# Reordering TensorE's work around the updates of a fused LoRA feed-forward kernel

## The chip, the cores and the metric

The kernel runs on one NeuronCore of a Trainium2 chip. The metric is device time in microseconds (us), median of the runs; lower is better. Three runs of the kernel before the change gave 234.1, 232.58 and 235.53 us. A separate profiled execution took 235.85 us; its trace spans 234.1 us from the first to the last instruction.

## The reference

For each of 8 batches, x is 512 tokens by 2048 features, all float32. With A, B the adapter of that batch (rank 16, one of 8, chosen by an id):

```python
Bx   = einsum('bni,bri->bnr', x, B[ids])          # 16 numbers per token
c    = einsum('bnr,bor->bno', Bx, A[ids])          # back to 2048 features
base = einsum('bsi,oi->bso', c, W_org)             # 2048 x 2048 weight
q    = einsum('bi,ki->bk', c.mean(axis=1), Wq)
coef = softmax(q @ lora_keys.T / sqrt(128))        # 8 experts
h    = einsum('bsi,eir->bser', c, lora_down)       # rank 64 each
y    = x + base + einsum('be,bser,ero->bso', coef, h, lora_up)
```

Everything behind Bx is linear in 16 numbers per token, apart from the softmax over 8 scores per batch. So y = x + Bx times a matrix M of 16 x 2048 for each batch, where M is a picked piece of A W plus a weighted sum of (A down) up.

## The kernel before, in words

**Setup (to about 97 us).** SyncE's queue loads the adapters, down and Wq, W in 8 transfers, up in 2, and the first x. TensorE multiplies all 8 adapters by W (`w_chunk`, L230) into four banks of PSUM, which become `p_sb`. Batch 0's own small products stand between these.

**The loop over batches.** x lies transposed, features on partitions, as 16 chunks of 128 features by 512 tokens; a half of a batch, "x(b,0)" or "x(b,1)", is 8 chunks, 2 MB and one transfer; a quarter is 4 chunks. SBUF holds four batches (`SLOTS`); the result is added in place and stored from there, in halves "y(b,0)" and "y(b,1)" of 2 MB, for batches 0 and 7 in four pieces of 1 MB. For a batch b+1, TensorE does, in this order of need:

- `bx(b+1, q)`, q = 0..3 (L266): the quarter's part of Bx. Quarters 0 and 1 wait for x(b+1,0), quarters 2 and 3 for x(b+1,1).
- `add_quarters` (L273) after ScalarE has copied bx_ps to xq; ScalarE then makes xr and a sum (L383, L386).
- `pick_m` (L286): the A W part of M, into m_ps.
- `scores` (L277), then VectorE's `score_max` (L434), ScalarE's `exponentials` (L390), VectorE's `scale_g` (L439, L444).
- `delta` k = 0..3 (L295): the experts' part of M, added in m_ps. ScalarE copies M to m_sb (`copy_m`, L395).
- `updates(b+1, i)`, i = 0..3 (L310): M times Bx for quarter i, in two pairs of PSUM banks. VectorE adds each pair into x in place (`add_update`, L454, 8 per batch). There are three pairs, so TensorE can be at most three pairs ahead of VectorE.

**What sets the order.** Each engine runs a program written out by hand, in order, with semaphore waits. TensorE interleaves the small steps of b+1 and b+2 with `updates(b, ...)` as the loop at the end of its program says. VectorE's order is that of its own loop. SyncE's program at the end alternates: it waits for the adds of half number n and issues its store, then waits until the store of half n-1 has landed and issues the load of the x half that takes its place (L204 to L208). All of these transfers go through one queue, and its program is the same in both kernels. The last load, x(7,1), is issued right ahead of the store y(4,1), and behind it stand only stores.

Of the kernel before, what the change touches and what calls it, by code (L numbers as in the profile page):

```python
# [14 lines left out]
def lora_ffn(nc, x, ids, ids_rep, a_tab, b_tab, w_gq, w_main, up, consts, y):  # L15
    NB, XH, _, HC, S = x.shape
# [23 lines left out]
    with ctx:  # L40
# [173 lines left out]
        def _(pe):  # L214
# [65 lines left out]
            def pick_m(b, first, end):  # L280
                for j in range(OJ):
                    if first and b > 0 and j == 0:
                        pe.wait_ge(m_copied, b)
                    if b == 0:
                        pe.wait_ge((p_act, p_dve)[j % 2], j // 2 + 1)
                    mm = nc.tensor.matmul(m_ps[TILE * j:TILE * j + R, :], pick[:, b, :],  # L286
                                          p_sb[:, j * S:(j + 1) * S], start=first, stop=end)
                if end:
                    mm.then_inc(m_mm, 1)
# [56 lines left out]
            w_chunk(14)  # L346
            delta(0, 3, False, False)
            w_chunk(15)
            bx(1, 0)
            pick_m(0, False, True)  # L350
            bx(1, 1)

            for b in range(NB):
                updates(b, 0)
                if b == 0:
                    bx(1, 2)
                    bx(1, 3)
                if b + 1 < NB:
                    add_quarters(b + 1)
                    pick_m(b + 1, True, False)  # L360
                    scores(b + 1)
                updates(b, 1)
                if b + 2 < NB:
                    bx(b + 2, 0)
                    bx(b + 2, 1)
                updates(b, 2)
                if b + 1 < NB:
                    for k in range(KE):
                        delta(b + 1, k, False, k == KE - 1)
                updates(b, 3)  # L370
                if b + 2 < NB:
                    bx(b + 2, 2)
                    bx(b + 2, 3)

        @block.scalar
        def _(act):
            def quarters(b):
                act.wait_ge(bx_mm, b + 1)
                nc.scalar.copy(xq[:, :], bx_ps[:, :]).then_inc(xq_done, 1)  # L379

            def x_rows(b):
                act.wait_ge(x_mm, b + 1)
                nc.scalar.activation(xr[:, b % 2, :], bx_ps[:, :], ACT.Copy,  # L383
                                     accum_out=x_sum[:, :]).then_inc(xr_done, 1)
                act.wait_ge(xr_done, b + 1)
                nc.scalar.mul(sum_wide[:, :], ones[:, :], x_sum[0:R, :]).then_inc(wide_done, 1)  # L386

            def exponentials(b):
                act.wait_ge(max_done, b + 1)
                nc.scalar.activation(sexp[:, :], bx_ps[:, 0:E], ACT.Exp, bias=neg_max[:, :],  # L390
                                     accum_out=ssum[:, :]).then_inc(exp_done, 1)

            def copy_m(b):
                act.wait_ge(m_mm, b + 1)
                nc.scalar.copy(m_sb[:, b % 2, :], m_ps[:, :]).then_inc(m_copied, 1)  # L395

            act.dma_start(consts_sb[:, :], consts).then_inc(const_in, 16)
            act.dma_start(ids_i[:, :], ids_rep).then_inc(ids_in, 16)
            _, adapter = nc.values_load_multi_w_load_instructions(
                ids[0:1, 0:NB], engines=[mybir.EngineType.Activation], min_val=0, max_val=NA - 1)  # L400
            for b in range(NB):
                act.dma_start(b_sb[:, b, 0:C * R],
                              b_tab[bass.ds(adapter[b], 1), :, :, :].rearrange("a p c r -> (a p) (c r)")
                              ).then_inc(b_in[b], 16)

            act.wait_ge(gq_used, C)
            nc.scalar.copy(g_sb[:, :], g_ps).then_inc(g_copied, 1)
            act.wait_ge(gt_mm, 1)
            nc.scalar.copy(gt[:, :, :].rearrange("p k m -> p (k m)"), g_ps).then_inc(gt_copied, 1)
            act.wait_ge(ka_mm, 1)  # L410
            nc.scalar.mul(ka[:, :, :].rearrange("r b e -> r (b e)"), q_ps[0:R, 0:NB * E],
                          SCORE_SCALE).then_inc(ka_copied, 1)
            quarters(0)
            act.wait_ge(ones_set, 1)
            x_rows(0)
            exponentials(0)
            for j in (0, 2):
                act.wait_ge(p_mm, j + 1)
                nc.scalar.copy(p_sb[:, j * S:(j + 1) * S], y_ps[:, j * S:(j + 1) * S]).then_inc(p_act, 1)
            copy_m(0)  # L420
            quarters(1)
            for b in range(NB):
                if b + 1 < NB:
                    x_rows(b + 1)
                    exponentials(b + 1)
                    copy_m(b + 1)
                if b + 2 < NB:
                    quarters(b + 2)

        @block.vector  # L430
        def _(dve):
            def score_max(b):
                dve.wait_ge(scores_mm, b + 1)
                nc.vector.tensor_reduce(neg_max[:, :], bx_ps[:, 0:E], AX.X, ALU.max,  # L434
                                        negate=True).then_inc(max_done, 1)

            def scale_g(b):
                dve.wait_ge(exp_done, b + 1)
                nc.vector.reciprocal(srec[:, :], ssum[:, :]).then_inc(rec_done, 1)  # L439
                dve.wait_ge(rec_done, b + 1)  # L440
                se = sexp[:, :].rearrange("p (k h) -> p k h", h=2)
                for h in range(2):
                    half = slice(h * P // 2, (h + 1) * P // 2)
                    nc.vector.scalar_tensor_tensor(g_scaled[half, :, :], gt[half, :, b * R:(b + 1) * R],  # L444
                                                   srec[half, :],
                                                   se[half, :, h].unsqueeze(2).broadcast_to([P // 2, KE, R]),
                                                   ALU.mult, ALU.mult).then_inc(g_scaled_done, 1)

            def add_update(b, i, h):
                n = (b * XP + i) * 2 + h  # L450
                dve.wait_ge(y_mm, n + 1)
                pair = n % PAIRS * 2 * S
                at = chunks(b, i * XC + 2 * h, 2)
                nc.vector.tensor_tensor(at, y_ps[:, pair:pair + 2 * S], at, ALU.add).then_inc(y_added, 1)  # L454

            nc.vector.memset(xq[:, :], 0.0).then_inc(zeros_set, 1)  # L456
            nc.vector.memset(ones[:, :], 1.0).then_inc(ones_set, 1)
            nc.vector.memset(b_sb[:, :, C * R:BW], 0.0).then_inc(pad_set, 1)
            dve.wait_ge(ids_in, 16)
            nc.vector.tensor_copy(ids_f[:, :], ids_i[:, :]).then_inc(ids_cast, 1)  # L460
            dve.wait_ge(const_in, 16)
            dve.wait_ge(ids_cast, 1)
            nc.vector.scalar_tensor_tensor(pick[:, :, :], ids_f[:, :].unsqueeze(2).broadcast_to([P, NB, R]),
                                           adapter_sb, row_sb.unsqueeze(1).broadcast_to([P, NB, R]),
                                           ALU.is_equal, ALU.mult).then_inc(pick_set, 1)
            dve.wait_ge(gq_used, C)
            nc.vector.tensor_copy(q_sb[:, :], q_ps[:, 0:K]).then_inc(q_copied, 1)  # L467
            dve.wait_ge(wat_mm, 1)
            nc.vector.tensor_copy(wat[:, :], q_ps[:, 0:NB * R]).then_inc(wat_copied, 1)
            score_max(0)  # L470
            dve.wait_ge(gt_copied, 1)
            scale_g(0)
            for j in (1, 3):
                if j < OJ - 1:
                    dve.wait_ge(p_mm, j + 1)
                else:
                    dve.wait_ge(w_used, C)
                nc.vector.tensor_copy(p_sb[:, j * S:(j + 1) * S], y_ps[:, j * S:(j + 1) * S]).then_inc(p_dve, 1)  # L478
            for b in range(NB):
                add_update(b, 0, 0)  # L480
                add_update(b, 0, 1)
                if b + 1 < NB:
                    score_max(b + 1)
                add_update(b, 1, 0)
                if b + 1 < NB:
                    scale_g(b + 1)
                add_update(b, 1, 1)
                for i in (2, 3):
                    for h in range(2):
                        add_update(b, i, h)  # L490


# [56 lines left out]
```

## Time and profile before

| | |
|---|---|
| median of 3 runs | 234.1 us |
| profiled execution | 235.85 us |
| its span | 234.1 us |
| TensorE matmul busy | 208.4 us (89%) |
| VectorE busy | 85.0 us (36%) |
| ScalarE busy | 24.8 us (11%) |
| moved by DMA | 95.65 MB, mean 409 GB/s |
| chain that ended last | PE 48%, DMA 36%, DVE 7% |

The busy share of TensorE counts pipelined matmuls, at either clock, and does not say that TensorE sets the end. The DMA row and the GB/s row of the page cut the span in 40 slices of 5.85 us. The chain names, going back from the last instruction, what released what.

### The profile page before, as it was taken

The numbers are of one execution on the slowest core, as the hardware profiler recorded it, in microseconds if no ns is written. First come the engines' busy times: TensorE is split into PE (matmuls) and PEld (weight loads), VectorE is DVE, ScalarE is ACT, GpSimd is POOL, SyncE is SP. The second block draws the span as 40 slices with busy tenths as digits, with TensorE's granted clock in tenths as the row PEclk, the third lists the DMA queues.
The fourth block names the chain that finished last, engine by engine and source line by source line (L and its number), as shares of the span: only waits on it lengthen the run. The fifth ranks groups of instructions, "written<-read, shape, count | busy, mean of one in ns | idle before, by whom it ended". The sixth has DMA issues, their size and how long they took to land.

```text
span 234.1 us, 2500 instructions
## 1 busy us (share of the span) xinstructions
PE 208.4 (89%) x1088; PEld 69.5 (30%) x1088; DVE 85.0 (36%) x105; ACT 24.8 (11%) x62; POOL 0.2 (0%) x4
## 2 busy tenths in 40 slices
PE   7699899999999999989999999699399986999940
PEld 3255454343444233222222222121122221132300
DVE  1000000000100000238676768547613785374960
ACT  0020010000200001130211302002100301200000
POOL 0000000000000000000000000000000000000000
PEclk9999999999999999999999999889758999779655
DMA  6999999999999999999999999999999999987798
GB/s 164 421 408 427 425 420 428 431 420 434 419 437 420 431 423 434 428 426 416 426 421 406 406 374 445 417 434 434 423 440 428 420 445 417 434 356 333 314 417 344
DMA packets 9514, 95.65 MB, mean 409 GB/s; under 512 B 1184, under 2 KB 2336, under 8 KB 3616
## 3 DMA queue, kind: packets, MB, share of 16 engines
q1 hardware_dynamic: 8064, 94.38, 96.0%
q10 hardware_dynamic: 1440, 1.13, 1.6%
q8 instruction: 8, 0.13, 0.2%
q14 instruction: 2, 0.02, 0.0%
HBM read 61.95 MB, written 33.55 MB: 408 GB/s over the span
## 4 chain that ended last, share of the span: by engine, by line
PE 48%; DMA 36%; DVE 7%; SPq 2%; ACT 2%; issue 0%
PE y_ps L230 24%; DMA out_y<-xs 15%; DMA xs<-in_x 12%; DMA xs<-in_w_main 9%; PE bx_ps L266 8%; DVE xs L454 7%; PE m_ps L295 7%; PE y_ps L310 6%; SPq L148 2%; PE bx_ps L273 2%; ACT xr L383 1%; ACT sum_wide L386 1%; PE bx_ps L277 0%; PE y_ps L242 0%; PE m_ps L286 0%
## 5 line engine op out<-in xcount | busy, mean ns | idle before, releaser
L454 DVE TENSOR_TENSOR xs<-y_ps,xs 128x1024 f32<-128x1024 f32 x64 | 75.3, 1220 | 44.5 <-PE y_ps L310 44.3
L230 PE MATMUL y_ps<-xs,a_sb 128*128 128x512 f32 x128 | 57.7, 599 | 0.9 <-DMA xs<-in_w_main 0.9
L310 PE MATMUL y_ps<-xr,m_sb 16*128 16x512 f32 x256 | 45.7, 704 | 1.0 <-DVE xs L454 0.9
L266 PE MATMUL bx_ps<-xs,b_sb 128*32 128x512 f32 x256 | 35.4, 673 | 8.9 <-DMA xs<-in_x 8.9
L230 PEld LDWEIGHTS y_ps<-xs,a_sb 128*128 128x128 f32 x128 | 23.5, 190 | 32.0 <-issue 30.1
L295 PE MATMUL m_ps<-up_sb,g_scaled 128*16 128x512 f32 x256 | 32.3, 640 | 0.0
L310 PEld LDWEIGHTS y_ps<-xr,m_sb 16*128 16x128 f32 x256 | 14.7, 200 | 26.7 <-issue 13.4
L222 PE MATMUL y_ps<-xs,a_sb 128*128 128x512 f32 x32 | 16.6, 599 | 2.3 <-DMA xs<-in_w_gq 2.3
L266 PEld LDWEIGHTS bx_ps<-xs,b_sb 128*32 128x32 f32 x256 | 7.4, 116 | 32.3 <-issue 28.3
L295 PEld LDWEIGHTS m_ps<-up_sb,g_scaled 128*16 128x16 f32 x256 | 6.6, 101 | 25.3 <-issue 24.2
L434 DVE TENSOR_REDUCE neg_max<-bx_ps 128x1 f32<-128x8 f32 x8 | 1.3, 166 | 34.4 <-PE bx_ps L277 34.4
L478 DVE COPY p_sb<-y_ps 128x512 f32<-128x512 f32 x2 | 1.4, 692 | 30.2 <-PE y_ps L230 30.2
L395 ACT COPY m_sb<-m_ps 128x512 f32<-128x512 f32 x8 | 4.7, 585 | 64.3 <-PE m_ps L295 62.1
L273 PE MATMUL bx_ps<-xq,consts_sb 128*128 128x512 f32 x16 | 8.9, 638 | 0.7 <-ACT xq L379 0.7
L379 ACT COPY xq<-bx_ps 128x512 f32<-128x512 f32 x8 | 4.7, 585 | 39.0 <-PE bx_ps L266 39.0
L286 PE MATMUL m_ps<-p_sb,pick 128*16 128x512 f32 x64 | 8.4, 597 | 0.0
L223 PEld LDWEIGHTS y_ps<-xs,a_sb 128*128 128x128 f32 x32 | 6.1, 190 | 7.7 <-issue 7.7
L467 DVE COPY q_sb<-y_ps 128x128 f32<-128x128 f32 x1 | 0.3, 291 | 18.1 <-PE y_ps L223 18.1
L317 PE MATMUL m_ps<-xq 128*128 128x512 f32 x6 | 5.5, 1086 | 1.4 <-DVE xq L456 1.4
L383 ACT ACTIVATE xr<-bx_ps 128x512 f32<-128x512 f32 x8 | 4.8, 598 | 14.2 <-PE bx_ps L273 14.2
L223 PE MATMUL y_ps<-xs,a_sb 128*128 128x128 f32 x32 | 6.1, 274 | 0.0
L222 PEld LDWEIGHTS y_ps<-xs,a_sb 128*128 128x128 f32 x32 | 4.8, 191 | 4.0 <-issue 2.8
(32 smaller groups left out, 34.7 us busy)
## 6 DMA issues: line engine op xcount, KB each, us to landing
xs<-in_x SPq DMA_DIRECT2D x16, 2048.0 KB, 16.9
out_y<-xs SPq DMA_DIRECT2D x12, 2048.0 KB, 17.5
xs<-in_w_main SPq DMA_DIRECT2D x8, 2048.0 KB, 21.1
out_y<-xs SPq DMA_DIRECT2D x8, 1024.0 KB, 7.4
xs<-in_w_gq SPq DMA_DIRECT2D x8, 640.0 KB, 11.8
up_sb<-in_up SPq DMA_DIRECT2D x2, 2048.0 KB, 26.1
b_sb<-in_b_tab ACTq DMA_DIRECT2D x8, 128.0 KB, 16.7
a_sb<-in_a_tab SPq DMA_DIRECT2D x1, 768.0 KB, 8.3
```

The lines of the kernel that those rows point to most:

```text
L222: nc.tensor.matmul(g_ps, a_sb[:, c, :], gq[:, c, 0:ER], **on)
L223: nc.tensor.matmul(q_ps[:, 0:K], a_sb[:, c, :], gq[:, c, ER:GW], **on).then_inc(gq_used, 1)
L230: mm = nc.tensor.matmul(y_ps[:, j * S:(j + 1) * S], a_sb[:, n, :], w_ring[:, at, j * S:(j + 1) * S], start=(n == 0), stop=(n == C - 1))
L266: mm = nc.tensor.matmul(bx_ps[at:at + TILE, :], b_sb[:, b, c * R:c * R + TILE], chunks(b, c), start=(c < 4), stop=(c >= C - 4))
L273: nc.tensor.matmul(bx_ps[:, :], sum_sb, xq[:, :], start=True, stop=True).then_inc(x_mm, 1)
L286: mm = nc.tensor.matmul(m_ps[TILE * j:TILE * j + R, :], pick[:, b, :], p_sb[:, j * S:(j + 1) * S], start=first, stop=end)
L295: mm = nc.tensor.matmul(m_ps[TILE * j:TILE * j + R, :], g_scaled[:, k, :], up_sb[:, k, j * S:(j + 1) * S], start=first, stop=end)
L310: mm = nc.tensor.matmul(y_ps[:, bank * S:(bank + 1) * S], m_sb[rows, b % 2, i * P:(i + 1) * P], xr[rows, b % 2, :], start=True, stop=True)
L317: nc.tensor.matmul(m_ps[:, :], xq[:, 0:P], xq[:, :], start=True, stop=True)
L379: nc.scalar.copy(xq[:, :], bx_ps[:, :]).then_inc(xq_done, 1)
L383: nc.scalar.activation(xr[:, b % 2, :], bx_ps[:, :], ACT.Copy, accum_out=x_sum[:, :]).then_inc(xr_done, 1)
L454: nc.vector.tensor_tensor(at, y_ps[:, pair:pair + 2 * S], at, ALU.add).then_inc(y_added, 1)
```

## The change

TensorE's loop is rewritten. Quarters 2 and 3 of x(b+1) go behind `updates(b, 0)`; all four `updates(b, ...)` go ahead of `delta(b+1)`; quarters 0 and 1 of x(b+2) go last in the body. VectorE's and ScalarE's loops follow.

```diff
@@ tensor
+            pick_m(0, False, True)
             bx(1, 0)
-            pick_m(0, False, True)
             bx(1, 1)
             for b in range(NB):
                 updates(b, 0)
-                if b == 0:
-                    bx(1, 2)
-                    bx(1, 3)
+                if b + 1 < NB:
+                    bx(b + 1, 2)
+                    bx(b + 1, 3)
+                updates(b, 1)
                 if b + 1 < NB:
                     add_quarters(b + 1)
                     pick_m(b + 1, True, False)
+                updates(b, 2)
+                if b + 1 < NB:
                     scores(b + 1)
-                updates(b, 1)
+                updates(b, 3)
+                if b + 1 < NB:
+                    for k in range(KE):
+                        delta(b + 1, k, False, k == KE - 1)
                 if b + 2 < NB:
                     bx(b + 2, 0)
                     bx(b + 2, 1)
-                updates(b, 2)
-                if b + 1 < NB:
-                    for k in range(KE):
-                        delta(b + 1, k, False, k == KE - 1)
-                updates(b, 3)
-                if b + 2 < NB:
-                    bx(b + 2, 2)
-                    bx(b + 2, 3)
@@ vector
             for b in range(NB):
-                add_update(b, 0, 0)
-                add_update(b, 0, 1)
+                for i in range(3):
+                    for h in range(2):
+                        add_update(b, i, h)
                 if b + 1 < NB:
                     score_max(b + 1)
-                add_update(b, 1, 0)
+                add_update(b, 3, 0)
                 if b + 1 < NB:
                     scale_g(b + 1)
-                add_update(b, 1, 1)
-                for i in (2, 3):
-                    for h in range(2):
-                        add_update(b, i, h)
+                add_update(b, 3, 1)
```

ScalarE's steps keep their order; its loop is only written shorter.

TensorE's program from the last two batches on, before. The first row is `updates(5, 3)`, the second `bx(7, 2)` and `bx(7, 3)`.

```order
L310 MATMUL y_ps<-xr,m_sb 128x512 x4
L266 MATMUL bx_ps<-xs,b_sb 32x512 x8
L310 MATMUL y_ps<-xr,m_sb 128x512 x4
L273 MATMUL bx_ps<-xq,consts_sb 128x512
L286 MATMUL m_ps<-p_sb,pick 16x512 x4
L277 MATMUL bx_ps<-ka,sum_wide 128x8
L310 MATMUL y_ps<-xr,m_sb 128x512 x8
L295 MATMUL m_ps<-up_sb,g_scaled 16x512 x16
L310 MATMUL y_ps<-xr,m_sb 128x512 x20
```

The same stretch of TensorE's program in the changed kernel. The first two rows are `delta(6)` and quarters 0 and 1 of x(7), the third is `updates(6, 0)`.

```order
L295 MATMUL m_ps<-up_sb,g_scaled 16x512 x16
L266 MATMUL bx_ps<-xs,b_sb 32x512 x8
L310 MATMUL y_ps<-xr,m_sb 128x512 x4
L266 MATMUL bx_ps<-xs,b_sb 32x512 x8
L310 MATMUL y_ps<-xr,m_sb 128x512 x4
L273 MATMUL bx_ps<-xq,consts_sb 128x512
L286 MATMUL m_ps<-p_sb,pick 16x512 x4
L310 MATMUL y_ps<-xr,m_sb 128x512 x4
L277 MATMUL bx_ps<-ka,sum_wide 128x8
L310 MATMUL y_ps<-xr,m_sb 128x512 x4
L295 MATMUL m_ps<-up_sb,g_scaled 16x512 x16
L310 MATMUL y_ps<-xr,m_sb 128x512 x16
```

What moved: `updates(6, 0)` stands ahead of the quarters that need x(7,1), and `updates(6, 3)` stands ahead of `delta(7)` where it stood behind it. Of the 20 matmuls that were last, 16 are still behind the delta.

VectorE's program at the same place, before: two adds of batch 6 end the row of seven, and 13 stand behind `scale_g(7)`.

```order
L454 TENSOR_TENSOR xs<-y_ps,xs 128x1024 x7
L434 TENSOR_REDUCE neg_max<-bx_ps 128x1
L454 TENSOR_TENSOR xs<-y_ps,xs 128x1024
L439 RECIPROCAL srec<-ssum 128x1
L444 SCALAR_TENSOR_TENSOR g_scaled<-gt,srec,sexp 64x64 x2
L454 TENSOR_TENSOR xs<-y_ps,xs 128x1024 x13
```

And in the changed kernel: six adds of batch 6 stand ahead of `score_max(7)`.

```order
L449 TENSOR_TENSOR xs<-y_ps,xs 128x1024 x7
L429 TENSOR_REDUCE neg_max<-bx_ps 128x1
L449 TENSOR_TENSOR xs<-y_ps,xs 128x1024
L434 RECIPROCAL srec<-ssum 128x1
L439 SCALAR_TENSOR_TENSOR g_scaled<-gt,srec,sexp 64x64 x2
L449 TENSOR_TENSOR xs<-y_ps,xs 128x1024 x9
```

What moved: four adds of a batch have gone from behind the scaling to ahead of the maximum of the scores.

## Rows read from the trace of the kernel before

**Rows 1.** The page, 40 slices of the span (DMA busy in tenths, GB/s), and totals.

```profile
PEclk9999999999999999999999999889758999779655
DMA  6999999999999999999999999999999999987798
GB/s 164 421 408 427 425 420 428 431 420 434 419 437 420 431 423 434 428 426 416 426 421 406 406 374 445 417 434 434 423 440 428 420 445 417 434 356 333 314 417 344
```

**Rows 2.** The chain of waits: start us, us, what.

```profile
144.47 14.53 DMA xs<-in_x
...
164.31 19.04 DMA out_y<-xs
...
183.37 14.54 DMA xs<-in_x
```

**Rows 3.** Single stores (L174) of the tail: issue, then time to landing.

```profile
L174 SPq DMA_DIRECT2D out_y<-xs x1: 332/332/332, 198.4 to 198.4; - x1
...
DMA to landing us min/median/max: 14.1/14.1/14.1
...
L174 SPq DMA_DIRECT2D out_y<-xs x1: 333/333/333, 209.5 to 209.5; - x1
...
DMA to landing us min/median/max: 7.9/7.9/7.9
...
L174 SPq DMA_DIRECT2D out_y<-xs x1: 332/332/332, 217.4 to 217.4; - x1
...
DMA to landing us min/median/max: 6.3/6.3/6.3
...
L174 SPq DMA_DIRECT2D out_y<-xs x1: 332/332/332, 226.4 to 226.4; - x1
...
DMA to landing us min/median/max: 7.2/7.2/7.2
```

**Rows 4.** Windows of the tail: busy by engine, granted clock, DMA share, GB/s.

```profile
204.00:208.00 4.00, 3.29 (x24) 1.55 (x18) 2.82 (x6) 1.14 (x5) 0.00 (x0) 1.00 0.99 422
208.00:210.40 2.40, 2.40 (x12) 0.32 (x12) 2.37 (x3) 0.00 (x0) 0.00 (x0) 0.53 0.67 287
...
215.00:218.30 3.30, 2.83 (x12) 0.60 (x8) 3.30 (x3) 0.00 (x0) 0.00 (x0) 1.00 0.22 94
218.30:232.50 14.20, 6.83 (x22) 2.51 (x20) 8.11 (x8) 0.00 (x0) 0.00 (x0) 0.50 0.98 411
```

**Rows 5.** Timeline of TensorE: start us, us, line, operation, idle before and releaser.

```profile
168.93 3.64 PE L266 MATMUL bx_ps<-xs,b_sb 128*32 128x512 f32 x16 [3.28 <-DMA xs<-in_x]
172.51 2.09 PE L310 MATMUL y_ps<-xr,m_sb 16*128 16x512 f32 x8
...
191.29 3.63 PE L295 MATMUL m_ps<-up_sb,g_scaled 128*16 128x512 f32 x32
...
197.96 3.58 PE L266 MATMUL bx_ps<-xs,b_sb 128*32 128x512 f32 x16 [1.97 <-DMA xs<-in_x]
201.47 1.14 PE L310 MATMUL y_ps<-xr,m_sb 16*128 16x512 f32 x8
...
209.00 4.88 PE L295 MATMUL m_ps<-up_sb,g_scaled 128*16 128x512 f32 x32
```

**Rows 6.** Timeline of VectorE and ScalarE in the tail, same columns.

```profile
202.64 2.36 DVE L454 TENSOR_TENSOR xs<-y_ps,xs 128x1024 f32<-128x1024 f32 x2 [4.26 <-PE y_ps L310]
...
205.29 0.17 DVE L434 TENSOR_REDUCE neg_max<-bx_ps 128x1 f32<-128x8 f32 x1 [0.30 <-PE bx_ps L277]
...
207.41 0.15 DVE L439 RECIPROCAL srec<-ssum 128x1 f32<-128x1 f32 x1
...
207.60 0.59 DVE L444 SCALAR_TENSOR_TENSOR g_scaled<-gt,srec,sexp 64x64 f32<-64x64 f32 x2
...
213.96 0.58 ACT L395 COPY m_sb<-m_ps 128x512 f32<-128x512 f32 x1 [8.11 <-PE m_ps L295]
...
214.98 11.43 DVE L454 TENSOR_TENSOR xs<-y_ps,xs 128x1024 f32<-128x1024 f32 x10 [3.27 <-PE y_ps L310]
```

**Rows 7.** Windows of the first updates, same columns as the windows of the tail.

```profile
126.00:130.00 4.00, 4.00 (x33) 1.03 (x26) 2.66 (x3) 0.90 (x2) 0.00 (x0) 1.00 0.99 401
130.00:133.00 3.00, 2.77 (x20) 0.65 (x18) 2.21 (x3) 1.45 (x5) 0.00 (x0) 1.00 1.01 431
133.00:137.00 4.00, 4.00 (x38) 0.98 (x38) 3.58 (x6) 0.00 (x0) 0.00 (x0) 1.00 0.99 336
```

More of the change, by code:

```diff
@@ L420, in _ @@
             copy_m(0)
[L421 to L428, printed above, removed]
+            for b in range(1, NB):
+                quarters(b)
+                x_rows(b)
+                exponentials(b)
+                copy_m(b)
         @block.vector
```

## The prediction

> **What bounds the kernel now.** I read the page first: the DMA engines are at nine tenths or more in slices 2 to 35 and move 374 to 445 GB/s there; only the last five slices fall, to 356, 333, 314, 417 and 344 [rows 1]. So it is the transfers that take the time, and TensorE's 89% is not the bound. The chain of waits says the same of the middle: from 129 us on it runs over stores that take 19 us and loads that take 14.5 us to land, each waiting in a full queue [rows 2]. In a full queue halves land 4.87 us apart: x(7,1) lands at 183.37 + 14.54 = 197.9 and y(5,1) at 198.4 + 14.1 = 212.5, with y(4,1) and y(5,0) between, so 14.6 us for three.
>
> The tail is where the queue runs dry, and it does so in an uneven way. The DMA share is 0.67 at 208.0 to 210.4 and 0.22 at 215.0 to 218.3 [rows 4]. Yet y(6,0), issued at 209.5, lands only at 217.4, 4.9 us after y(5,1) [rows 3]: some of the 16 DMA engines run about 4 us behind the others, and while the others are idle these still work on what came before. A transfer has landed when the last engine is through. So the hole at 208 costs nothing at the end, and of the second one the end feels only this: y(6,1) is issued at 217.4, exactly when y(6,0) has landed everywhere, and lands 6.3 us later at 223.7 instead of 4.87. The price of the hole for the last engine is about 1.4 us. From there the four pieces of y(7,·) land by 226.4 + 7.2 = 233.6, or 2.48 each.
>
> Why is y(6,1) late? In the old order all of batch 6's updates stand behind x(7,1) (197.96), and its last quarter stands behind delta(7) as well, which takes 4.88 us from 209.00 [rows 5]; so VectorE adds the last two pairs of batch 6 from 214.98 on [rows 6].
>
> **The change, part by part.** No instruction is added or removed on any engine and the queue's program is the same; the edit is order alone.
>
> *Batch 6 in the tail.* x(7,1) is the last load, issued when a store has landed, behind full queues, so I leave it at 197.9. I take the old durations, the half-clock bx of 3.58 us included. `updates(6,0)` is now done ahead of it. bx ends at 201.5; an add starts 1.17 us after its pair's start (201.47 to 202.64 in [rows 5, 6]), so 202.6; four adds at 1.14 (11.43 / 10 [rows 6]) reach 207.2, and the second of them, at 204.9, lets y(6,0) go, 4.6 us earlier than the 209.5 of [rows 3]. The maximum takes 0.17, one add 1.14, reciprocal and scaling 0.8 (207.41 to 208.2): 209.3. The last add ends at 210.5 and y(6,1) is issued, 6.9 us earlier than 217.4. The engines that are ahead finish y(5,1) at about 208 and y(6,0) at about 213, so both stores stand in the queue by then and both holes close.
>
> *delta(7) and batch 7.* This is the new wait: TensorE has finished the updates and stands still until the scaling, then does delta in 3.6 to 4.9 us [rows 5]: 213.0 to 214.2. The copy takes 0.7 with its wait, the first add starts about 1.2 later, at 214.9 to 216.1, and eight adds take 9.1: 224.0 to 225.2, against 226.4. The four pieces of y(7,·) are issued at about 217.8, 220.1, 222.4 and 224.7. The engines that are behind finish y(6,1) at 222.3 and need the first piece 1.4 us ahead of that (6.3 - 4.87), by 220.9, and the last by 228.2. There are about 3 us in hand at each.
>
> *The sum.* y(6,0) lands at 217.4 as before, since the late engines never stopped; y(6,1) 4.87 later at 222.3; four pieces at 2.44 to 2.48 end at about 232.1. Against 233.6 that is 1.5 us. The bounds of this term: 0 if the hole moves on between later pieces, 3.4 if the late engines are no longer late, as the mean engine idles 0.33 x 2.4 + 0.78 x 3.3 = 3.4 us in the two holes [rows 4]. I take 1.5, since the landings of [rows 3] are those of the last engine, and nothing in the edit moves bytes from it to another.
>
> *The middle.* Every store of batch 0 becomes ready earlier, as its updates no longer wait behind bx(2) and delta(1). It is worth nothing while the queue is full, and it is. But a batch now has a serial chain: bx 1.9 (3.6 at half clock), a pair 1.2, four adds 4.6, maximum 0.2, one add 1.1, scaling 0.8, delta 3.6 (4.9), bx 1.9, updates(b+1,0) 1.1, in sum 16.4 us (19.4 with one half-clock bx and delta). The transfers of a batch take four halves, 19.5 us. So the chain fits, narrowly at the worst; and a store is issued about 5 us after its adds in the steady part and then stands in the queue for 19 [rows 2], which hides a slip of several us. Cost zero. At 126 to 130 and 133 to 137 us the engines are busy (share 0.99) but move 401 and 336 GB/s beside 431 between them [rows 7]: 0.3 + 0.9 = 1.2 us lost in which no engine is idle. The edit changes when y(0,·) and y(1,·) are issued, up to 5 us, and may deepen this loss, or end it; between -1.2 and +1.2 I take 0, as the queue's order is unchanged.
>
> The span becomes 234.1 - 1.5 = 232.6. The profiled execution took 235.85, 1.75 above the median of the three runs, so 234.3 for such an execution and **232.6 us** for the median.
>
> **A rule that speaks against the change.** Where TensorE idles ahead of x(6,0), its clock stands at half, and stays there through a bx of 3.64 us, updates of 2.09 and the first part of a delta [rows 5]; at full clock the updates take 1.14. The Trainium skill (TensorE: Matmul & The Clock Gate, Loop structure matters more than you think) warns of waits for a DMA between groups of matmuls, as the array's clock drops to half and the matmuls behind run cold. By that rule the change, which puts idle time both ahead of delta and ahead of x(b+1,1), should lengthen the chain; the trace agrees that such drops happen here, and what they would cost is the third rival.
>
> **Rivals.**
>
> 1. *The late engines catch up, and the whole hole is won.* For it: the mean engine idles 3.4 us. Against it: y(6,0) needs 7.9 us to land beside an almost idle set of engines [rows 3, 4]. It gives 234.1 - 3.4 = 230.7. If the loss of 1.2 us in the middle goes as well, 229.4 or a little less.
>
> 2. *Nothing is won.* Either the loss of the middle grows by as much as the tail gains, or delta(7), now alone on the path between two groups of adds, leaves a hole between y(6,1) and y(7,·) that the late engines feel too; it decides if the first add of batch 7 starts after about 218.6. Against it: the 3 us in hand. It gives 234.1.
>
> 3. *The clock stays at half and the chain becomes the bound: slower.* At half clock a batch's chain is bx 3.6, pair 1.7, adds 4.6, 0.2, 1.1, 0.8, delta 7.2, bx 3.6, updates 2.1: 24.9 us against 19.5. From x(5,1) at 159.0 [rows 2] two batches reach bx(7,2) at 208.8 instead of 198.0, and the tail at half clock adds 3.6 + 1.7 + 4.6 + 2.1 + 7.2 + 0.7 + 1.7 + 9.1 = 30.7: last add at 239.5. A 1 MB piece in an empty queue lands 6.3 - 2.4 = 3.9 later, at 243.4 against 233.6: 243.9 us. It decides when the last add comes after 229.7. For it: 10 us at half clock around 170 (two slices at 7 and 5 in [rows 1]). Against it: TensorE came back to full clock within 4 us of 197.96, on the updates of 1.14 at 201.47 [rows 5], and a late chain leaves less idle time.
>
> **How the numbers follow.** Forecast (1 to 2.2 us won) 0.50; rival 1 0.17, and with the middle won too 0.09; rival 2 0.20; rival 3 0.04. The range is 230.2 to 234.6: it takes in the forecast, rivals 1 and 2 and a few tenths for the spread of the runs (232.58 to 235.53 for three), and leaves out the largest gain and rival 3. About 2% is what a measurement of this kernel can tell from no change: under 229.4 with 0.09, over 238.8 with 0.04, between them 0.87.
>
> **What would show it.** The DMA row of the changed kernel's page should show nine tenths to the last slice but one or two, without the 7s, and SyncE's queue should issue y(6,0) at about 203 to 205 and y(6,1) at 209 to 211. y(6,1) should land near 222.3 and the pieces 2.45 apart. A new idle time of about 2.5 us should stand on TensorE ahead of each delta, released by the scaling (g_scaled). If y(6,0) lands well before 217, the late engines have changed and the gain is larger; if the GB/s around 118 to 140 us fall by more than before, the gain is eaten there. Last adds later than 229.7 would mean rival 3.

## The result: 5% slower

The changed kernel takes 246.1 us (median of 4 runs, 245.6 to 247.3) against 233.9 of the kernel before in the same session: a ratio of 1.050, 95% interval 1.045 to 1.054. The profiled execution took 245.63 us, with a span of 243.8. Forecast were 232.6 us and a range of 230.2 to 234.6: wrong in sign and by 13.5 us. Ratios here leave out every run that is more than 1.5% above the fastest of its kernel; where that matters, the spread of all runs stands beside the ratio.

The page of the changed kernel, 40 slices of the span: granted clock, DMA share, GB/s.

```profile
PEclk9999999999999999997985997995997995897955
DMA  5999999999999999999999999999999998528688
GB/s 167 422 406 438 418 425 423 428 430 427 429 430 422 430 427 430 422 423 419 425 413 403 368 433 431 430 430 430 427 430 427 427 425 363 237 86 344 258 344 344
```

The transfers fill the queue as before through 33 slices (to about 201 us). Then comes a hole of far greater size than that of [rows 1]: 237 and 86 GB/s in two slices. And the clock row, which held 9 for 25 slices (146 us) in [rows 1], now falls in each batch from the 19th slice on.

The stores y(5,1), y(6,0) and y(6,1) alone, issue and time to landing:

```profile
L174 SPq DMA_DIRECT2D out_y<-xs x1: 332/332/332, 204.6 to 204.6; - x1
...
DMA to landing us min/median/max: 8.0/8.0/8.0
...
L174 SPq DMA_DIRECT2D out_y<-xs x1: 332/332/332, 217.7 to 217.7; - x1
...
DMA to landing us min/median/max: 6.3/6.3/6.3
...
L174 SPq DMA_DIRECT2D out_y<-xs x1: 332/332/332, 223.9 to 223.9; - x1
...
DMA to landing us min/median/max: 6.3/6.3/6.3
```

y(5,1) lands at 212.6, as before (212.5). y(6,0), which the prediction had at 205, is issued at 217.7; in [rows 3] it was 209.5. Both stores of batch 6 now find an empty queue (6.3 us), and the DMA engines idle for some 7 us ahead of the first, as the last two of these windows show (busy by engine, clock, DMA share, GB/s). The first window lies inside a delta and has TensorE at half its clock:

```profile
204.00:208.00 4.00, 4.00 (x24) 0.85 (x20) 0.56 (x1) 0.00 (x0) 0.00 (x0) 0.50 0.89 377
...
210.40:212.60 2.20, 2.20 (x20) 0.47 (x16) 0.25 (x1) 0.00 (x0) 0.00 (x0) 1.00 0.12 45
212.60:219.00 6.40, 6.40 (x48) 1.91 (x40) 5.07 (x5) 1.67 (x4) 0.00 (x0) 1.00 0.10 41
```

The chain of waits says why. It used to run over transfers from 129 us on; now, once the loads of W are in (28 us), it never leaves the compute engines. Start, us, what; first the step from batch 0 to 1 whole, then the deltas and the start of bx(7,2):

```profile
98.45 1.07 PE y_ps L310 x8
99.52 1.85 PE bx_ps L266 x16
101.37 1.07 PE y_ps L310 x8
...
104.48 1.08 PE y_ps L310 x8
105.59 2.36 DVE xs L449 x2
...
108.02 1.13 DVE xs L449
...
109.90 5.12 PE m_ps L295 x32
115.02 1.72 PE bx_ps L266 x16
116.74 1.07 PE y_ps L310 x8
...
128.19 6.21 PE m_ps L295 x32
...
212.32 1.85 PE bx_ps L266 x16
```

From updates(0,0) at 98.45 to updates(1,0) at 116.74 are 18.3 us; the next batch takes 19.4, and so on in turn, 18.8 in the mean. x(7,1) still lands at 197.9 us, but bx(7,2) starts at 212.32: 14.4 us late, where before it waited for the load. The seven deltas take 5.12, 6.21, 5.06, 6.18, 5.05, 6.17 and 5.09 us in the chain, 38.9 in all; at full clock one takes 3.63 in this place (in the chain of the kernel with most filler, below), so 13.5 us are the clock's, 12.0 of them in the six deltas ahead of bx(7,2). The group's row on the page:

```profile
L295 PE MATMUL m_ps<-up_sb,g_scaled 128*16 128x512 f32 x256 | 43.0, 825 | 13.3 <-DVE g_scaled L439 13.3
```

13.3 us of idle time stand ahead of the deltas, seven waits of 1.9 us for the scaling. In the kernel before there were none, and a batch took 14.1 us in its chain, counted here from `updates(0,1)` to `updates(1,1)`:

```profile
104.02 1.07 PE y_ps L310 x6
...
118.11 1.07 PE y_ps L310 x6
```

The accounts close at the last engine: the landings of y(6,0), y(6,1) and the first piece of batch 7 (235.9) lie 11.4, 6.2 and 5.7 us apart where a full queue needs 4.87, 4.87 and 2.45. That is 11.1 us lost, against 1.4 before; the difference is the 9.7 us by which the span grew. The profiled execution of before was one of its slower ones and that of the changed kernel its fastest, so the medians differ by more, 12.2.

### The profile page after: what moved, and what is told of

Its sections match the earlier page's. It is cut to its first block, busy times and chain, and to the rows that moved or that the text cites. A ratio compares the mean times of both kernels' runs of the same rounds, so it can differ in the third digit from the quotient of the medians.

```text
span 243.8 us, 2500 instructions
## 1 busy us (share of the span) xinstructions
PE 216.8 (89%) x1088; PEld 71.8 (29%) x1088; DVE 84.2 (35%) x105; ACT 24.8 (10%) x62; POOL 0.2 (0%) x4
## 3 DMA queue, kind: packets, MB, share of 16 engines
q10 hardware_dynamic: 1440, 1.13, 1.5%
## 4 chain that ended last, share of the span: by engine, by line
PE 70%; DVE 15%; DMA 9%; SPq 2%; issue 1%; DVEq 0%; ACT 0%
PE y_ps L230 23%; PE m_ps L295 18%; DVE xs L449 13%; PE bx_ps L266 12%; PE y_ps L310 10%; DMA xs<-in_w_main 9%; PE m_ps L286 4%; PE bx_ps L273 3%; SPq L148 2%; DVE g_scaled L439 2%; DVEq L40 0%; PE y_ps L242 0%; SPq L162 0%; ACT m_sb L393 0%; DVE srec L434 0%
## 5 line engine op out<-in xcount | busy, mean ns | idle before, releaser
L295 PE MATMUL m_ps<-up_sb,g_scaled 128*16 128x512 f32 x256 | 43.0, 825 | 13.3 <-DVE g_scaled L439 13.3
L310 PE MATMUL y_ps<-xr,m_sb 16*128 16x512 f32 x256 | 47.9, 667 | 3.0 <-DVE xs L449 2.2
L266 PE MATMUL bx_ps<-xs,b_sb 128*32 128x512 f32 x256 | 31.3, 596 | 0.0
L295 PEld LDWEIGHTS m_ps<-up_sb,g_scaled 128*16 128x16 f32 x256 | 7.9, 123 | 47.1 <-issue 28.0
L286 PE MATMUL m_ps<-p_sb,pick 128*16 128x512 f32 x64 | 9.2, 597 | 0.0
## 6 DMA issues: line engine op xcount, KB each, us to landing
xs<-in_w_gq SPq DMA_DIRECT2D x8, 640.0 KB, 11.7
```

Of the source, the lines that this page charges most:

```text
L266: mm = nc.tensor.matmul(bx_ps[at:at + TILE, :], b_sb[:, b, c * R:c * R + TILE], chunks(b, c), start=(c < 4), stop=(c >= C - 4))
L295: mm = nc.tensor.matmul(m_ps[TILE * j:TILE * j + R, :], g_scaled[:, k, :], up_sb[:, k, j * S:(j + 1) * S], start=first, stop=end)
L310: mm = nc.tensor.matmul(y_ps[:, bank * S:(bank + 1) * S], m_sb[rows, b % 2, i * P:(i + 1) * P], xr[rows, b % 2, :], start=True, stop=True)
```

## The experiments

**Theory C** (clock): TensorE waits in each batch for VectorE's adds and for the scaling; its clock then falls to 1.2 GHz and the delta behind runs cold, that is at this lower level. The cold deltas are most of the 14.4 us. **Theory S** (serial): the chain through seven adds and the scaling to delta is too long by itself. **Theory D** came with the later runs: putting updates next to each other, paced by VectorE's adds, is what lets TensorE's clock fall.

### Work that does nothing, in the waits

Edit of the first of two kernels; `nought` is a 128x16 tile of zeros (the lines that declare and clear it are left out here, and the count 2 is a constant in the kernel):

```diff
                 updates(b, 3)
+                if b + 1 < NB:
+                    for _ in range(2):
+                        for j in range(OJ):
+                            nc.tensor.matmul(m_ps[TILE * j:TILE * j + R, :], nought[:, :],
+                                             up_sb[:, 0, j * S:(j + 1) * S], start=False, stop=False)
                 if b + 1 < NB:
                     for k in range(KE):
```

> The changed kernel plus two groups of TensorE work between updates(b,3) and delta(b+1): each is four products of zeros (128x16) with up_sb, added into m_ps, some 1.8 us, as long as TensorE now waits for the scaling (1.9 us). No result changes. In the changed kernel the seven deltas of the loop take 38.9 us against 24.9 at full clock. Theory C (the wait ahead of delta lets the granted clock fall to half, and that costs 14 us): the deltas go back to 3.6 us, a batch takes 16.8 instead of 18.9 us, updates(6,1) comes 2 to 3 us late instead of 14, and the kernel takes 234 to 237 us although it does more. Theory S (the chain from the adds over the scaling to delta is too long in itself, whatever the clock): 245 to 247 us as now, or slower by what the added work overhangs.

Measured: 238.8 us median of 10 runs, 234.7 to 242.6 (ratio of its fastest runs 1.004, 0.999 to 1.010). The spread goes with the mean granted clock of each run: 0.950, 0.960 and 0.962 gave 234.7, 235.3 and 234.9 us; 0.937 gave 239.2 and 239.4, 0.933 gave 241.2 and 0.924 gave 242.6. One program, one stretch of work, 8 us apart, and the time goes with the clock. The median lies between the two expectations: only three of the ten runs reach theory C's 234 to 237. The profiled execution took 239.4; in windows of 8 us around its deltas the granted clock is 0.79 in two batches, 1.00 in three and 0.69 in the last, so the filler held the clock in some batches and not in all.

The second has one more such group, between `scores(b + 1)` and `updates(b, 3)`.

> The changed kernel with three groups of products of zeros instead of two: one (0.9 us) between scores and updates(b,3), where TensorE waits for the adds, two ahead of delta. No result changes. Theory C (half clock is most of the loss): the mean granted clock is above that of the kernel with two groups (0.924 to 0.962) or as its best runs, and the time goes with it: 234.5 to 236 us where the clock is at 0.95 or more, and one line of time against clock holds for both kernels. If the added work costs what it takes: 6 to 7 batches x 0.9 us more, 241 to 249 us.

Measured: 234.4 us (232.9 to 235.3, 10 runs), ratio 0.999 (0.995 to 1.003), clock 0.968 to 0.972 in all runs. With some 19 us more work on TensorE than the changed kernel has (21 groups of 0.9 us), it is 11.7 us faster, and 0.1 us under the range that theory C gave. Its page and its chain of waits:

```profile
PEclk9999999999999999999999999999999999999755
...
L298 PE MATMUL m_ps<-up_sb,g_scaled 128*16 128x512 f32 x256 | 29.6, 594 | 0.5
```

```profile
98.38 1.07 PE y_ps L313 x8
...
109.83 3.63 PE m_ps L298 x32
...
115.18 1.07 PE y_ps L313 x8
...
126.63 3.63 PE m_ps L298 x32
...
200.22 1.85 PE bx_ps L269 x16
```

Every delta takes 3.63 us and every batch 16.8, to the tenth. bx(7,2) starts at 200.2, 12.1 us earlier than in the changed kernel and 2.3 us behind the 197.9 at which x(7,1) landed there (in this execution it lands at 196.9). This splits the 14.4 us of lateness: 12.1 are the clock, 2.3 are the serial chain at full clock. The deltas of the changed kernel alone account for 12.0 of the 12.1. Theory C holds in what the clock costs; theory S has a sixth of it.

### VectorE scales one add earlier

```diff
             for b in range(NB):
-                for i in range(3):
+                for i in range(2):
                     for h in range(2):
                         add_update(b, i, h)
+                add_update(b, 2, 0)
                 if b + 1 < NB:
                     score_max(b + 1)
-                add_update(b, 3, 0)
+                add_update(b, 2, 1)
                 if b + 1 < NB:
                     scale_g(b + 1)
+                add_update(b, 3, 0)
                 add_update(b, 3, 1)
```

> The changed kernel with VectorE's maximum behind five adds and its scaling behind six instead of seven. TensorE's program is the changed one. The scaling is ready about 1.1 us sooner, the wait ahead of delta falls from 1.9 to 0.8 us. By the serial chain alone seven times 1.1 us is saved in front of the tail: 246.1 - 7 = 239 us. If the clock then holds through the deltas, another 5 to 10 us: 232 to 236. If nothing changes: 246.

Measured: 234.8 us (233.1 to 236.9, 10 runs), ratio 1.003 (0.999 to 1.008). Moving two short steps on VectorE gives back 11.3 us, in the range expected for a clock that holds; but it does not hold throughout.

```profile
L295 PE MATMUL m_ps<-up_sb,g_scaled 128*16 128x512 f32 x256 | 37.9, 737 | 5.4 <-DVE g_scaled L439 5.4
```

```profile
108.78 3.63 PE m_ps L295 x32
...
124.45 4.99 PE m_ps L295 x32
...
200.44 1.85 PE bx_ps L266 x16
```

The wait is 0.8 us instead of 1.9. The clock still falls once in each batch from the second on, but for less of it: deltas of 5.0 instead of 5.1 and 6.2 in turn. A batch takes 16.8 us in the mean, so bx(7,2) comes at 200.4, where the kernel with the most filler has it. Of the 11.9 us by which bx(7,2) is earlier than in the changed kernel, 6.7 are the scaling (1.1 in each of six batches) and 5.1 the shorter deltas (28.7 us for 33.8). Two different roads to the same chain give the same time.

### Both mends

> The changed kernel with the two mends together: the scaling behind six adds instead of seven, and products of zeros (one group of 0.9 us ahead of updates(b,3), one ahead of delta) in what TensorE still waits. No result changes. If lateness of the chain and the granted clock are the whole story, the deltas take 3.6 us at a clock of about 0.97, a batch takes under 16 us, TensorE meets x(7,1) at 198, the queue never runs dry and the time is that of the two kernels with half adds, 233.0 to 234.0 us against 234.4 of before (ratio 0.994 to 0.998). Without a story of that kind: 235 or more, since this kernel does 13 us more on TensorE.

Measured: 234.3 us (232.2 to 234.8, 12 runs), ratio 0.998 (0.995 to 1.001), clock 0.942 to 0.965. No wait is left ahead of delta, and the queue does not run dry in its profile:

```profile
DMA  5999999999999999999999999999999999999993
...
L298 PE MATMUL m_ps<-up_sb,g_scaled 128*16 128x512 f32 x256 | 29.5, 593 | 0.0
```

The expectation's 233.0 to 234.0 was missed by 0.3; a gain over the kernel before cannot be told from none.

### Useful work in the wait

`bx(b + 2, 0)` and `bx(b + 2, 1)` go ahead of the delta instead of behind it.

> The changed kernel with quarters 0 and 1 of x(b+2) ahead of delta(b+1) instead of behind it: 1.85 us of useful work in the wait of 1.9 us. Theory C: the clock holds, delta takes 3.6 us, a batch takes 18.9 - 1.85 - 2.05 = 15.0 us; TensorE is ahead of the loads again, bx(7,2) starts when x(7,1) lands at 198, and the kernel takes 231.5 to 233.5 us, as the prediction's tail had it. Theory S alone (delta stays at 5.1 to 6.2 us for another reason than the wait): a batch takes 17.0 us, bx(7,2) comes 3 to 4 us late, 235 to 237 us.

Measured: 242.6 us (242.4 to 243.0), ratio 1.033 (1.029 to 1.038). Both expectations miss. TensorE's and ScalarE's timeline in the second batch:

```profile
124.05 1.72 PE L310 MATMUL y_ps<-xr,m_sb 16*128 16x512 f32 x4 [0.25 <-DVE xs L449]
...
125.69 3.64 PE L266 MATMUL bx_ps<-xs,b_sb 128*32 128x512 f32 x16
...
129.11 4.69 PE L295 MATMUL m_ps<-up_sb,g_scaled 128*16 128x512 f32 x32
...
133.88 0.59 ACT L393 COPY m_sb<-m_ps 128x512 f32<-128x512 f32 x1 [8.29 <-PE m_ps L295]
```

No wait for the scaling is left, and the clock falls all the same, already within updates(b,3) (the pair takes 1.72 instead of 1.13). What ran cold before was the delta; now it is the bx ahead of it and part of the delta. A wait of 1.9 us is therefore not what the fall needs. Besides, the copy of M (0.7 us with its wait) is now bare, which bx had hidden.

### Shorter adds

Each add takes only the first of its two chunks, so half of the updates are missing from the output, in the changed order and in the order of "delta between" below:

```diff
-                at = chunks(b, i * XC + 2 * h, 2)
-                nc.vector.tensor_tensor(at, y_ps[:, pair:pair + 2 * S], at, ALU.add).then_inc(y_added, 1)
+                at = chunks(b, i * XC + 2 * h, 1)
+                nc.vector.tensor_tensor(at, y_ps[:, pair:pair + S], at, ALU.add).then_inc(y_added, 1)
```

> The changed kernel with every add_update cut to the first of its two chunks, so half of the updates are left out of the output; VectorE's add takes 0.6 us instead of 1.14 and TensorE never waits for a free pair. The scaling still stands behind the add of updates(b,3), about 1.5 us behind TensorE's last matmul. A batch loses 1.8 us of the chain: 235 to 238 us if the half-clock deltas stay, 232 to 234 if they go too.

Measured: 233.4 us (232.9 to 233.8), ratio 0.997 (0.994 to 0.999), at clocks of 0.916 to 0.928. That is the time which the expectation had for warm deltas; they stay cold in part, yet the queue stays full: with VectorE's part of the chain halved, the chain affords a low clock.

```profile
L295 PE MATMUL m_ps<-up_sb,g_scaled 128*16 128x512 f32 x256 | 39.5, 765 | 5.9 <-DVE g_scaled L439 5.9
```

The group takes 39.5 us where it took 43.0 in the changed kernel and 29.6 with most filler, behind waits of 0.8 us.

> The order with delta between updates 2 and 3, with every add cut to half, so half of the updates are left out of the output. With full adds this order ran at clocks of 0.89 to 0.93 and 236 to 245 us, the clock falling behind each stretch of updates(b,3) and updates(b+1,0) that goes at the pace of VectorE's adds. Theory D (that pace makes TensorE light enough for the clock to fall): without it the clock stays at full level to about 150 us, a batch takes 14 us, 232 to 234 us. If the stretch of updates lowers the clock by itself, the falls stay at the same places and the time stays at 236 to 242.

Measured: 233.5 us (233.3 to 234.5), ratio 0.997 (0.994 to 1.000). Its page:

```profile
PEclk9999999999999999999999999999978879979555
DMA  5999999999999999999999999999999999999995
```

The clock holds for 29 slices, and the DMA row has no hole at all: this is what the transfers alone allow, about 1 us under the kernel before.

### The parts of the change, and another order

**The quarters alone**: old order, with quarters 2 and 3 of x(b+1) behind updates(b,0).

> One part of the change alone: quarters 2 and 3 of x(b+1) go behind updates(b,0), all else of the old order stays (delta between updates 2 and 3, maximum behind two adds, scaling behind three). TensorE's work of a batch is the same 13.8 us, with waits of 0.65 us for xq and 0.45 us for the sum: 14.9 us a batch, far under 18.8. If the loss lies in putting all updates ahead of delta (theory D: TensorE then goes at the pace of VectorE's adds, three pairs ahead at most, waits, and its clock falls): 233 to 235 us, no change, deltas of 3.6 us in most batches. If it lies in moving the quarters: 240 us or more.

Measured: 238.0 us (237.7 to 238.3), ratio 1.015 (1.011 to 1.019). Neither expectation. TensorE now waits for xq and for the sum; one cold bx of 3.2 us at 115.8 comes on top, and y(1,0) is issued at 126.66 instead of 122.44. At this point the queue holds little, and it runs dry; the store's issue, and two windows:

```profile
126.66 0.33 SPq L174 DMA_DIRECT2D out_y<-xs  x1
```

```profile
122.00:126.00 4.00, 3.95 (x34) 1.25 (x34) 2.62 (x6) 0.36 (x2) 0.00 (x0) 1.00 0.72 305
126.00:130.00 4.00, 4.00 (x40) 1.03 (x40) 2.89 (x3) 0.05 (x1) 0.00 (x0) 1.00 0.71 299
```

In a kernel bound by transfers that loss is never made up: x(7,1) lands 4.0 us later, at 186.16 + 15.73 = 201.9, and the kernel takes 3.6 us more.

**Updates ahead of delta alone**: the quarters, scores and VectorE's order stay, delta goes behind updates(b,3).

> The other part alone: delta(b+1) goes behind updates(b,3), the quarters, the scores and VectorE's order stay as before. Theory D: at full clock a batch takes 15 us (1 us more than before, in waits for adds), with half-clock deltas as in the changed kernel 16.5 to 17.5; six batches from 99 us reach 198 to 204, so 234 to 240 us. If this part costs nothing in itself: 234 us and deltas of 3.6 us.

Measured: 238.4 us (238.1 to 239.1), ratio 1.018 (1.013 to 1.022). As theory D had it: a batch takes 17.5 us, the deltas 3.6 to 6.4, bx(7,2) starts at 202.5, 4.6 us later than before (x(7,1) itself lands 0.9 later, at 198.8), and slices of 274 and 266 GB/s stand in the tail. The two parts cost 3.6 and 4.0 us; together 12.2.

**Delta between updates 2 and 3**, quarters 2 and 3 behind updates(b,0):

> A new order from the changed kernel: updates(b,0), quarters 2 and 3 of x(b+1), updates(b,1), add_quarters, pick_m, scores, updates(b,2), quarters 0 and 1 of x(b+2), delta(b+1), updates(b,3); VectorE takes the maximum behind four adds and scales behind five. It keeps updates(b,0) ahead of x(b+1,1) and puts 5.4 us of TensorE's work between updates 2 and 3, in which VectorE catches up and the scaling is hidden. Theory D: a batch takes about 14 us, deltas 3.6 us; bx(7,2) starts when x(7,1) lands at 198; y(6,0) is issued at 203 to 205, y(6,1) at 213 to 215, the last add ends at 223 to 225, and the kernel takes 232.0 to 233.5 us for 234.6 of before. If theory D is wrong and moving the quarters is the cost: 240 us.

Measured: six runs of 235.8 to 245.2 us, median 242.1, at clocks of 0.932 down to 0.891: a miss of nearly 9 us, and too wide a spread for a ratio. The profiled execution took 240.3 us. VectorE's and TensorE's timeline at the first fall:

```profile
128.37 4.62 DVE L448 TENSOR_TENSOR xs<-y_ps,xs 128x1024 f32<-128x1024 f32 x4 [3.53 <-PE y_ps L310]
...
130.71 3.53 PE L266 MATMUL bx_ps<-xs,b_sb 128*32 128x512 f32 x16
```

In this order updates(b,3) and updates(b+1,0) stand together, TensorE issues a pair whenever one of VectorE's adds ends, and the bx behind is cold. One batch earlier the same stretch left the bx behind it warm (1.92 us at 115.00). With half adds the same order holds its clock for 29 slices and takes 233.5. So in this order the pace of the adds matters for the clock; theory D has these two for it. It has the half adds in the changed order against it, where the deltas stayed cold: a wait for the scaling was left there, and nothing here separates the two.

**Scores early**: the changed kernel with scores behind pick_m and VectorE's old order.

> The changed kernel with the scores of b+1 right behind pick_m and VectorE's old order (maximum behind two adds, scaling behind three), delta(b+1) still behind all updates. No wait for the scaling is left ahead of delta; TensorE waits in smaller pieces for VectorE's adds (three pairs) and 0.65 us for xq. Theory C: deltas of 3.6 us, a batch 16.5 to 17.5 us, 235 to 239 us. Theory S in the form that it is the late scaling: the same; but if delta behind all updates is itself the price, the deltas are short and the batch still takes over 18 us, 243 to 247.

Measured: 258.1 us (257.5 to 258.9), ratio 1.100 (1.095 to 1.105): far outside every expectation. The scaling is ready long before it is needed, and it does not help:

```profile
129.29 3.21 PE L310 MATMUL y_ps<-xr,m_sb 16*128 16x512 f32 x8 [0.77 <-DVE xs L447]
132.43 4.92 PE L295 MATMUL m_ps<-up_sb,g_scaled 128*16 128x512 f32 x32
```

The last pairs wait for their banks, behind adds that themselves began late, since quarters, xq, sum and scores now stand between updates 0 and 1. Six adds nearly in a row (126.05 to 133.77) with TensorE at their heels, then a cold delta: 20.4 us a batch.

**The new order in the tail alone**: old order to batch 5, new order for batch 6.

> The old order for batches 0 to 5, the new one for batch 6 alone: updates(6,0) ahead of x(7,1), all updates of 6 ahead of delta(7). If the tail of the prediction was right: y(6,0) issued at about 205, y(6,1) at 209 to 211, no hole in the DMA row, 1.0 to 2.2 us faster than before: 231.7 to 232.9 for 233.9. If the new order costs even where TensorE has a lead: 234 or slower.

Measured: 236.3 us median (233.9 to 237.9, 7 runs), ratio 1.003 (0.998 to 1.008). No gain. The seven runs fall in two groups: 233.9 to 234.6 at clocks of 0.933 to 0.941, and 236.3 to 237.9 at 0.920 to 0.927. The profiled execution is the slowest of all, 237.9, so what follows holds for that group. The store y(6,1), then two deltas and bx(7,2) on TensorE and the adds of batch 7:

```profile
L174 SPq DMA_DIRECT2D out_y<-xs x1: 332/332/332, 215.3 to 215.3; - x1
...
DMA to landing us min/median/max: 7.7/7.7/7.7
```

```profile
194.71 5.44 PE L295 MATMUL m_ps<-up_sb,g_scaled 128*16 128x512 f32 x32
...
203.60 1.92 PE L266 MATMUL bx_ps<-xs,b_sb 128*32 128x512 f32 x16
...
214.05 6.01 PE L295 MATMUL m_ps<-up_sb,g_scaled 128*16 128x512 f32 x32 [1.91 <-DVE g_scaled L455]
...
221.95 9.15 DVE L465 TENSOR_TENSOR xs<-y_ps,xs 128x1024 f32<-128x1024 f32 x8 [6.70 <-PE y_ps L310]
```

x(7,1) lands at 198.7 here, but delta(6) is cold and `updates(5,3)` and `updates(6,0)` stand behind it, so bx(7,2) starts 4.9 us late; y(6,0) is issued at 209.0 instead of 205 and y(6,1) at 215.3 instead of 209 to 211. y(6,1) still lands at 223.0, 4.9 us behind y(6,0), so the hole ahead of it is closed as forecast. But delta(7) now stands alone behind a wait and runs cold, the first add of batch 7 starts at 221.95, later than the 218.6 that the second rival gave as the point of decision, and the hole has moved between y(6,1) and the first piece of batch 7, which lands 5.2 us later where a full queue needs 2.45. No profile shows the tail of the faster group.

## Why the prediction was wrong

**The bound and the late engines: right.** The kernel before is bound by transfers, and a hole counts only at the engine that is last. The kernels whose DMA row shows no hole end at 233.4 and 233.5 us (half adds, ratios 0.997) and at 234.3 (both mends, 0.998), so the whole hole was worth about 1 us at most; the forecast had 1.5. The transfers of the middle also cost nothing, as forecast: x(7,1) lands at 197.9 in both kernels.

**The step that failed: "the chain fits".** The prediction summed a batch's chain to 16.4 us and held it against the 19.5 us in which four halves are moved. That is the wrong allowance. The loads of x(1) to x(3) are issued before the loop starts, so TensorE need not wait for loads in the first batches and must use this time to build a lead. The right allowance is that of the whole stretch: from bx(1,2) at 99.5 to x(7,1) at 197.9 it has six batches to do, 98.4 us, 16.4 a batch. Before, a batch took 14.1 us. By the prediction's own sum of 16.4 there was nothing left for an error, and by its own worst case of 19.4 the chain would have come 18 us late. "A slip of several us" was taken as one slip, where it is one per batch.

**The term that was mis-sized.** The chain is 16.8 us at full clock (the kernel with the most filler) and 18.8 as it ran. That 16.4 came so near to 16.8 is in part luck: the sum has four adds behind the second pair and leaves out what TensorE does there, `add_quarters`, `pick_m` and `updates(b,2)` (3.1 us in the chain), behind which only two adds are left to wait for (2.4 us). Of the 14.4 us, 2.3 come of the first figure and 12.1 of the clock. The wait of 1.9 us ahead of delta was forecast, at about 2.5, and so was a delta of 4.9; both were used once, in the tail, and the sum of the middle was set to zero.

**The rivals.** The third, with a chance of 0.04, was the mechanism: low clock, the chain becomes the bound, slower. Its price, 243.9 us, was 2 us short of the measured median, by another path: it had TensorE at half clock all through and only from 159 us on. Its sign came true: the last add ends at 238.8, later than 229.7. What happened is half clock in a fifth to a third of each batch, from the first one on (granted clock 0.86 over 104.4 to 116.7 us, 0.82 over 116.7 to 136.0). Against it the prediction held that a late chain leaves less idle time; the idle time is in the chain. The Trainium skill (TensorE: Matmul & The Clock Gate, Loop structure matters more than you think) has matmuls run cold behind long waits for a DMA. Here the wait was for VectorE and 1.9 us long; the trace agrees in the direction, with 13.5 us lost in cold deltas. The rival deserved more weight than 0.04.

**The tail: half right.** From bx(7,2) to the last landing the changed kernel needs 31 us where the old one took 35.6, but starting 14.4 us later, and in the queue-bound case the saving cannot exceed about 1 us. Done alone, the new tail gains nothing; in its profiled execution, deltas 6 and 7 run cold and the hole moves on behind y(6,1): that is the second rival's place.

**What is left open.** Which property of the stretch lowers the clock is not settled. The fall came with a wait of 1.9 us ahead of it, with one of 0.8, and with no wait but those for VectorE's adds; it went away with enough added products of zeros, and with shorter adds in one order but not in the other. The stretch of small matmuls at VectorE's pace is common to the falls; that it is the cause is not shown. Why TensorE's old order, with its updates apart, holds full clock to about 146 us was not tried further.

## What to carry to other kernels

Take a serial chain times the number of rounds, and compare it with the time from where it starts to where its last input lands, not with the period of the transfers: a kernel that prefetches has to keep a lead, and what is lost is lost once per round. Before moving TensorE's work so that it follows VectorE step by step, look for what lay between (here delta and bx between two groups of updates): in the old order VectorE caught up there and the clock held to about 146 us, and after the move the same matmuls cost up to 1.7 times as much. In a kernel like this one, with full queues, work that shortens the tail is worth only the hole at the last DMA engine.

## What the runs showed of the hardware

- TensorE's clock fell from 2.4 to 1.2 GHz with no idle time longer than 1.9 us, once a batch; a delta took 5.1 to 6.2 us for 3.6. With no wait for the scaling left it still fell (3.64 us for a bx of 1.9). Some 19 us of products of zeros in the waits raised the mean granted clock from 0.907 to 0.968 and the kernel got 11.7 us faster.
- One program (the first filler) ran between 234.7 and 242.6 us: its three fastest runs had mean clocks of 0.950 to 0.962, its slowest 0.924.
- The mean DMA engine idled 3.4 us in the two holes of [rows 4], and the last one to finish lost 1.4. A 2 MB store in an empty queue lands after 6.3 us, in a full one 4.87 us behind the one ahead.
